# A recommendation tower on one core: which table rows are fetched by one-hot matrix products, and how two PSUM banks take turns

## The chip, the cores and the metric

One core of a Trainium2 chip runs the whole program. The metric is device time in microseconds (us), lower is better. Engines are called as the profile calls them: PE is TensorE, PEld its weight loads, DVE VectorE, ACT ScalarE, POOL GpSimd, SP SyncE. An SPq or POOLq row is that engine's DMA issuing.

## The reference

2048 samples, 26 id columns, 26 embedding tables of 128 floats a row (1000, 1250, 12500 or, once, 125000 rows). Per sample the 26 fetched rows and one dense vector give all pairwise dot products, and three dense layers follow:

```
e  = stack([tbl_0[ids[:,0]], ..., tbl_25[ids[:,25]]], axis=1)     # 2048 x 26 x 128
sd = einsum('bfd,bd->bf', e, dense); ss = einsum('bfd,bgd->bfg', e, e)
z  = concat([dense, sd, upper triangle of ss (325 pairs)], axis=1)
h  = relu(concat([z, dense], 1) @ W_top1 + b_top1)                 # 607 -> 512
h  = relu(h @ W_top2 + b_top2)                                     # -> 256
y  = h @ W_top3                                                    # -> 1
```

## The kernel before, in words

The batch is cut into 16 tiles of 128 samples. Buffers that alternate by tile have an index u (0 or 1). Feature 0 is the dense vector, features 1 to 26 are the tables' rows (feature f comes from table f-1). All engines run the same order of tiles; tiles 0, 1, 14 and 15 are written out, 2 to 13 are a loop over pairs (`over_tiles`).

**Fetching.** Five "hot" features, all of tables of 1000 rows, are not gathered. Each table is loaded once to SBUF as 8 chunks of 125 rows (`SPq L274`) and split into three bf16 parts whose sum is the float value (`split`, L414, L419 on DVE, L490 on ACT). Per tile DVE compares the ids with the row numbers and writes a one-hot matrix (`make_onehot`, L363), and PE multiplies: 5 features x 8 chunks x 3 parts = 120 products (L586). The other 21 "cold" features are gathered by POOL, one indirect DMA each (L306), into `rows[u]`, and turned by PE transposes (L597), in six groups of up to four features.

**Two PSUM banks.** Products and transposes write `tp[0]` or `tp[1]`, up to four features at a time. DVE empties bank 0 and ACT empties bank 1 into `feats[u]` (L336 and L490). Groups 0, 2, 4 go to bank 1 and 1, 3, 5 to bank 0; the hot features 15, 18 go to bank 0 and 22, 23, 25 to bank 1. A copy whose features are not evenly spaced is done in several pieces (`copy_features`).

**A tile on PE** (t from 2 to 13): the one-hot products of tile t+1; the transposes of tile t, between which the four chunks of layer 1 of tile t-2 stand, after groups 0, 1, 3 and 5 (`LAYER1_AFTER`); then `gram_wait` for the last copies; then the dot products of tile t (the gram, L613, 64 instructions in four halves), with layer 2 (L635) and layer 3 (L648) of tile t-2 in between. DVE and ACT copy the grams out, and SP's DMAs pack them for layer 1. POOL may gather tile t+2 when DVE has staged its ids (`next_rows`), which is after the transposes of tile t.

**Tile 0** has the transposes first and then waits for all five splits (`split[2]`) before its 120 products.

Of the kernel before, what the change touches and what calls it, by code (L numbers as in the profile page):

```python
# [10 lines left out]
def hot_features(table_rows):  # L32

    return [1 + i for i, n in enumerate(table_rows) if n == 1000][-5:]


def build(nc, io):
# [17 lines left out]
    V, K = 1000, 125  # L55
    CH = V // K
    hot = hot_features([io[f"tbl_{i}"].shape[0] for i in range(FIELDS)])
    HOT = len(hot)
    HA = 2
    hot_of = (hot[:HA], hot[HA:])  # L60

    cold = [f for f in range(1, NF) if f not in hot]
    groups = [cold[i:i + 4] for i in range(0, len(cold), 4)]
    assert len(groups) == 6 and HOT == 5 and V <= 2048

# [3 lines left out]
    GROUPS_OF = ((1, 3, 5), (0, 2, 4))  # L69
    BANK_OF = (1, 0, 1, 0, 1, 0)  # L70
    EACH = len(GROUPS_OF[0])

    def group_turn(t, i):

        at = GROUPS_OF[BANK_OF[i]].index(i)
        if isinstance(t, int) and t < 2:
            return at if t == 0 else EACH + 2 + at
        return 2 + (EACH + 1) * t + at - (isinstance(t, int) and t == TILES - 1)

    def onehot_turn(t):  # L80

        if isinstance(t, int) and t < 3:
            return (EACH, EACH + 1, 2 * EACH + 2)[t]
        return 1 + (EACH + 1) * (t - 1)

# [21 lines left out]
    LAYER1_AFTER = (0, 1, 3, 5)  # L107
    LAYER1_AFTER_LAST = (0, 1, 2, 2)

    SHARES = ((0, 2), (2, 3), (3, CH))  # L110
# [16 lines left out]
    with ctx:  # L127
# [8 lines left out]
        rows = [sb(f"rows{u}", [P, NF * D]) for u in range(2)]  # L136
        dense = sb("dense", [P, TILES * P])
        ident = sb("ident", [P, P])
        table = sb("table", [K, HOT * CH * D])
        parts = [sb(f"table_part{i}", [K, HOT * CH * D], bf16) for i in range(3)]  # L140
        row_of = sb("row_of", [P, CH], i32)
        row_of16 = sb("row_of16", [K, CH * P], fp16)
        hot_ids = [sb(f"hot_ids{u}", [K, HOT * P], i32) for u in range(2)]
        hot_ids16 = sb("hot_ids16", [K, HOT * P], fp16)
        onehot = sb("onehot", [K, CH * HOT * P], bf16)
        feats = [sb(f"feats{u}", [P, P * PAD]) for u in range(2)]
        dots = [sb(f"dots{u}", [PAD, (NF - 1) * P]) for u in range(2)]
# [24 lines left out]
        table_loaded = [sem(f"table_loaded{s}") for s in range(HOT)]  # L172
        weights_loaded = sem("weights_loaded")
# [3 lines left out]
        split = [sem(f"split{i}") for i in range(3)]  # L177
        split_rest = sem("split_rest")
# [5 lines left out]
        hot_ids16_ready = sem("hot_ids16_ready")  # L184
        tiles_begun = sem("tiles_begun")
        gathered = [[sem(f"gathered{u}_{i}") for i in range(len(groups))] for u in range(2)]
        tp_ready = [sem(f"tp_ready{b}") for b in range(2)]
        tp_copied = [sem(f"tp_copied{b}") for b in range(2)]
        onehot_ready = sem("onehot_ready")
# [56 lines left out]
        def table_of(tensor, s):  # L246
            return tensor[:, s * CH * D:(s + 1) * CH * D]
# [8 lines left out]
        def load_hot_ids(eng, u, t):  # L256
            eng.dma_start(hot_ids[u][:, :], io["hot_ids"][bass.ds(t, 1), :].partition_broadcast(K)) \
               .then_inc(hot_ids_loaded[u], 16)
# [7 lines left out]
        def _(sp):  # L266
# [32 lines left out]
        def _(pool):  # L299
            def gather(u, k, t):  # L300
# [3 lines left out]
                for i, group in enumerate(groups):  # L304
                    for f in group:
                        pool.indirect_dma_start(  # L306
                            rows[u][:, f * D:(f + 1) * D], None, io[f"tbl_{f - 1}"][:, :],
# [43 lines left out]
        def _(dve):  # L351
# [5 lines left out]
            def make_onehot(u, t, first, last):  # L357

                if first == 0:

                    dve.wait_ge(hot_ids16_ready, t + 1)
# [40 lines left out]
            def next_rows(u, t):  # L402
                if there(t + 2):

                    stage_rows(u, t + 2)
# [371 lines left out]
```

## Time and profile before

| | |
|---|---|
| time, median of 3 runs | 462.15 us (461.85 to 463.97) |
| span of the profiled execution, first to last instruction | 460.1 us |
| mean granted TensorE clock, share of full | 0.967 |
| busy: PE / POOL / DVE / ACT | 372.8 / 331.1 / 212.3 / 186.2 us |

The profile gives the span of its one execution and no device time of its own; the span is 2.05 us under the median of the runs. Busy time sums what an engine did; an idle time with a releaser behind an arrow says what ended it. "PEclk" is the granted clock of the stretch, in tenths on the page and as a share in the windows (1.00 is 2.4 GHz).

### The profile page before, as it was taken

Reading aid. Unit: us, or ns where it says so; the run is one execution under the profiler, and the core shown is the slowest. Engines: PE = TensorE matmul, PEld = TensorE weight load, DVE = VectorE, ACT = ScalarE, POOL = GpSimd, SP = SyncE. Lnnn points to the kernel's source line nnn. Section 1 sums busy time; section 2 is a strip of 40 time slices with the busy share of each in tenths; the row PEclk is TensorE's granted clock in tenths of the full one; section 3 lists DMA queues with packets and bytes.
Section 4 is the critical chain, followed back from the end, with each engine's and each line's share of the span. In section 5 each row is a group of like instructions: output and inputs, shape, how many; then the busy total and the mean of one; then the engine's idle time right before and its main releaser. Section 6 shows DMA issues by size and latency. Waiting matters only on the chain.

```text
span 460.1 us, 10211 instructions
## 1 busy us (share of the span) xinstructions
PE 372.8 (81%) x4082; PEld 360.3 (78%) x4082; DVE 212.3 (46%) x440; ACT 186.2 (40%) x329; POOL 331.1 (72%) x347
## 2 busy tenths in 40 slices
PE   0100798889999999999796979989698987979597
PEld 0100598889999999999795979989597987969496
DVE  5142455266463737373634535373453734325152
ACT  1033334245444444544352533444244533435241
POOL 6777777787777777777777777777777777777510
PEclk9999999999999999999998997999799998989889
DMA  3477323232323232324232332423223232222200
GB/s 102 149 219 210 94 75 95 54 82 62 91 60 90 58 91 57 93 55 94 53 91 57 69 78 55 96 54 93 55 64 84 56 92 56 66 56 60 56 7 12
DMA packets 28648, 36.09 MB, mean 78 GB/s; under 512 B 8914, under 2 KB 20520, under 8 KB 28503
## 3 DMA queue, kind: packets, MB, share of 16 engines
q0 software_dynamic: 10880, 22.08, 20.4%
q1 hardware_dynamic: 15931, 9.29, 7.1%
q10 hardware_dynamic: 1820, 4.48, 2.8%
q8 instruction: 12, 0.20, 0.2%
q14 instruction: 5, 0.04, 0.0%
HBM read 32.73 MB, written 0.01 MB: 71 GB/s over the span
## 4 chain that ended last, share of the span: by engine, by line
POOL 57%; issue 22%; PE 8%; SPq 5%; DMA 4%; DVE 3%; ACT 0%; POOLq 0%
POOL rows L306 57%; DMA table<-in_tbl 4%; SPq L274 4%; PE gp L613 3%; PE tp L586 1%; DVE feats L336 1%; SPq L277 1%; PE tp L597 1%; PE h2p L635 1%; PE gp L736 1%; PE h1p L625 1%; DMA rows<-in_tbl,idx 1%; DVE table_part L419 1%; DVE table L414 0%; ACT table_part L490 0%
## 5 line engine op out<-in xcount | busy, mean ns | idle before, releaser
L306 POOL DMA_INDIRECT rows<-in_tbl,idx x336 | 328.0, 976 | 104.2 <-issue 101.8
L613 PE MATMUL gp<-feats 128*123 128x104 f32 x1024 | 123.8, 279 | 2.8 <-ACT feats L490 1.6
L613 PEld LDWEIGHTS gp<-feats 128*123 128x123 f32 x1024 | 119.9, 196 | 4.0 <-issue 3.1
L336 DVE COPY feats<-tp 128x256 f32<-128x256 f32 (+2 forms) x80 | 49.7, 654 | 156.2 <-PE tp L586 84.1
L597 PE MATMUL tp<-ident,rows 128*128 128x128 f32 x336 | 57.3, 293 | 78.1 <-DMA rows<-in_tbl,idx 47.3
L490 ACT ACTIVATE feats<-tp 128x512 f32<-128x512 f32 (+2 forms) x96 | 64.7, 741 | 138.0 <-PE tp L597 81.3
L586 PE MATMUL tp<-onehot,table_part 125*128 125x128 bf16 x1920 | 112.2, 221 | 3.4 <-DVE onehot L363 2.8
L586 PEld LDWEIGHTS tp<-onehot,table_part 125*128 125x128 bf16 x1920 | 110.8, 99 | 4.0 <-issue 2.3
L490 ACT ACTIVATE dots<-gp 27x208 f32<-27x208 f32 x128 | 78.7, 615 | 75.2 <-PE gp L613 74.5
L597 PEld LDWEIGHTS tp<-ident,rows 128*128 128x128 f32 x336 | 39.6, 148 | 88.3 <-issue 66.4
L327 DVE COPY dots<-gp 27x208 f32<-27x208 f32 x128 | 76.8, 600 | 43.4 <-PE gp L613 42.4
L363 DVE TENSOR_TENSOR onehot<-hot_ids,row_of 125x640 bf16<-125x640 f16 x128 | 55.5, 483 | 3.8 <-ACT hot_ids L490 3.8
L625 PE MATMUL h1p<-z,w1z 126*128 126x128 f32 x360 | 53.2, 286 | 0.0
L625 PEld LDWEIGHTS h1p<-z,w1z 126*128 126x128 f32 x360 | 48.1, 202 | 0.0
L635 PE MATMUL h2p<-h,w 128*128 128x128 f32 x248 | 32.4, 286 | 0.3 <-DVE h L473 0.3
L635 PEld LDWEIGHTS h2p<-h,w 128*128 128x128 f32 x248 | 30.7, 201 | 0.4 <-DVE h L473 0.4
L623 PE MATMUL h1p<-dense,w1d 128*128 (+1 forms) x120 | 24.2, 285 | 0.0
L505 ACT ACTIVATE h<-h1p,b 128x128 f32<-128x128 f32 x60 | 17.1, 368 | 13.2 <-PE h1p L625 12.0
L490 ACT ACTIVATE table_part<-table 125x1024 bf16<-125x1024 f32 x10 | 10.1, 1050 | 28.1 <-DMA table<-in_tbl 27.7
L623 PEld LDWEIGHTS h1p<-dense,w1d 128*128 128x128 f32 x120 | 19.7, 205 | 0.0
L414 DVE TENSOR_TENSOR table<-table,table_part 125x1024 f32<-125x1024 f32 x5 | 6.2, 1235 | 24.2 <-ACT table_part L490 24.2
L392 DVE TENSOR_SCALAR h<-h2p,b 128x128 f32<-128x128 f32 x30 | 9.1, 346 | 12.8 <-PE h2p L635 12.8
(35 smaller groups left out, 69.4 us busy)
## 6 DMA issues: line engine op xcount, KB each, us to landing
rows<-in_tbl,idx POOLq DMA_INDIRECT x336
hot_ids<-in_hot_ids ACTq DMA_DIRECT2D x14, 312.5 KB
table<-in_tbl SPq DMA_DIRECT2D x5, 500.0 KB
dense<-in_dense_by_tile SPq DMA_DIRECT2D x1, 1024.0 KB, 7.8
hot_ids<-in_hot_ids SPq DMA_DIRECT2D x2, 312.5 KB
z<-dots SPq DMA_DIRECT2D x16, 39.0 KB
w<-in_W_top SPq DMA_DIRECT2D x1, 512.0 KB
z<-dots SPq DMA_DIRECT2D x16, 30.0 KB
```

The costliest lines, as they stand in the source:

```text
L274: sp.dma_start(table_of(table, s).rearrange("k (c d) -> k c d", c=CH), io[f"tbl_{f - 1}"].rearrange("(c k) d -> k c d", k=K)).then_inc(tab ...
L306: pool.indirect_dma_start(rows[u][:, f * D:(f + 1) * D], None, io[f"tbl_{f - 1}"][:, :], bass.IndirectOffsetOnAxis(idx[u][:, f - 1:f], 0)) ...
L327: last = copy(dst[0:NF, h * HALF:(h + 1) * HALF, :, j], src[j * PAD:j * PAD + NF, :, j * (NF - 1):(j + 1) * (NF - 1)])
L336: last = copy(dst[:, f:f + (n - 1) * step + 1:step, :], src[:, at:at + n, :])
L363: made = dve.tensor_tensor(onehot[:, c * HOT * P:(c + 1) * HOT * P].rearrange("k (s b) -> k s b", b=P), hot_ids16[:, :].rearrange("k (s b) ...
L490: return act.activation(dst, src, ACT.Copy)
L586: last = pe.matmul(tp[b][:, s * P:(s + 1) * P], part[:, at:at + D], onehot[:, hots:hots + P], start=c == 0 and i == 0, stop=c == CH - 1 an ...
L597: last = pe.transpose(tp[b][:, m * P:(m + 1) * P], rows[u][:, f * D:(f + 1) * D], ident[:, :])
L613: last = pe.matmul(gp[h % 2][0:P - PAD + NF, c * P:c * P + PER * (NF - 1)], feats[u][:, b * PAD:(b + PER - 1) * PAD + NF], batch[:, b:b + ...
L623: pe.matmul(out, w1d[:, c * P:(c + 1) * P], dense[:, bass.ds(t * P, P)], start=True, stop=False)
L625: last = pe.matmul(out, w1z[0:zrows[q], q * N1 + c * P:q * N1 + (c + 1) * P], z[u][0:zrows[q], q * P:(q + 1) * P], start=False, stop=q == ...
L635: last = pe.matmul(out, w2[:, q * N2 + c * P:q * N2 + (c + 1) * P], h1[:, q * P:(q + 1) * P], start=q == 0, stop=q == C1 - 1)
```

## The change

- Seven hot features, not five: 22, 23, 24, 25 in one group and 9, 15, 18 in another. Feature 24 comes from a table of 1250 rows (10 chunks). That makes 58 chunks and 174 products a tile. 19 cold features are left, in five groups.
- The seven groups of a tile take the two banks strictly in turn (`bank_and_turn`), so a group changes its bank from tile to tile, and with it the engine that empties it. The four layer 1 chunks stand after cold groups 0, 1, 2 and 3; the last cold group has none behind it.
- A table load is two DMAs, 112 and 13 partitions, into room in `dots` and `stage`; the ids of the hot features are loaded to 128 partitions.
- The one-hot matrix is made by a comparison with a per-partition number (`tensor_scalar`) over the features of one group and chunk: 18 instructions a tile in place of 8. The converted ids are double-buffered.
- Tile 0 has its groups in an order of its own, and its products wait for their own feature's split.

```diff
-    return [1 + i for i, n in enumerate(table_rows) if n == 1000][-5:]
+HOT_GROUPS = ((22, 23, 24, 25), (9, 15, 18))
+COLD_GROUPS = ((1, 2, 3, 4), (5, 6, 7, 8), (10, 11, 12, 13), (14, 19, 20, 21), (16, 17, 26))
+K = 125
...
+    EACH = NC + NH
+    def bank_and_turn(u, k, t, kind, i):
+        if kind == "cold":
+            special = {0: (0, 1, 3, 5, 6)[i], 1: EACH + NH + i, TILES - 1: NH + EACH * (TILES - 1) + i}
+            c = EACH * u + NH + NH + i
+        else:
+            special = {0: (2, 4)[i], 1: EACH + i, 2: EACH + NH + NC + i}
+            c = EACH * u - EACH + NH + i
+        if isinstance(t, int) and t in special:
+            return special[t] % 2, special[t] // 2
+        return c % 2, EACH * k + c // 2
...
-    LAYER1_AFTER = (0, 1, 3, 5)
+    LAYER1_AFTER = (0, 1, 2, 3)
...
-                sp.dma_start(table_of(table, s).rearrange("k (c d) -> k c d", c=CH),
-                             io[f"tbl_{f - 1}"].rearrange("(c k) d -> k c d", k=K)).then_inc(table_loaded[s], 16)
-                if s == 2:
+                for k0, k1 in ((0, 112), (112, K)):
+                    sp.dma_start(staged[s][k0:k1].rearrange("k (c d) -> k c d", d=D), rows_by_chunk[k0:k1]) \
+                      .then_inc(table_loaded[s], 16)
+                if s == 3:
...
-                    made = dve.tensor_tensor(
-                        onehot[:, c * HOT * P:(c + 1) * HOT * P].rearrange("k (s b) -> k s b", b=P),
-                        hot_ids16[:, :].rearrange("k (s b) -> k s b", b=P),
-                        row_of16[:, c * P:(c + 1) * P].rearrange("k (s b) -> k s b", s=1).to_broadcast([K, HOT, P]),
-                        ALU.is_equal)
+                    made = dve.tensor_scalar(onehot[g][:, to:to + n * P],
+                                             hot_ids16[u][:, at + lo * P:at + (lo + n) * P],
+                                             row_of32[0:K, c:c + 1], None, ALU.is_equal)
...
             def tile0(u, k, t):          # DVE
+                for s in range(4):
+                    split_step(s)
+                empty_cold(copy, dve, 0, 0, 0, 0, 0)
+                for s in range(4, HOT + 1):
+                    split_step(s)
+                for g in range(NH):
+                    empty_hot(copy, dve, 0, 0, 0, 0, g)
+                    make_onehot(g, 1, 0, 1, 0, ends_of[g])
+                for i in range(1, NC):
+                    empty_cold(copy, dve, 0, 0, 0, 0, i)
...
+            SHARES = ((0, 0, 3), (0, 3, 6), (0, 6, ends_of[0]), (1, 0, 4), (1, 4, ends_of[1]))
```

`split_step(s)` on DVE subtracts the first part of table s (after ACT made it, and so after the table landed) and then makes the third part of table s-1. A DVE share of the one-hot matrix of tile t+2 stands behind each cold group of tile t.

Three places show how instructions move. First PE, the end of a tile in the loop. L597 (before) is a transpose, L623 and L625 a layer 1 chunk, L613 the gram. Before:

```order
L595 REGISTER_ALU
L597 MATMUL tp<-ident,rows 128x128 x4
L594 REGISTER_ALU
L597 MATMUL tp<-ident,rows 128x128
L623 MATMUL h1p<-dense,w1d 128x128
L625 MATMUL h1p<-z,w1z 128x128 x3
L602 REGISTER_ALU
L603 REGISTER_ALU
L608 REGISTER_ALU
L613 MATMUL gp<-feats 123x104 x8
```

Now, with L645 the transpose, L674 and L676 the chunk, L664 the gram:

```order
L645 MATMUL tp<-ident,rows 128x128 x4
L674 MATMUL h1p<-dense,w1d 128x128
L676 MATMUL h1p<-z,w1z 128x128 x3
L642 REGISTER_ALU
L620 REGISTER_ALU
L645 MATMUL tp<-ident,rows 128x128 x3
L651 REGISTER_ALU
L655 REGISTER_ALU
L659 ISA
L664 MATMUL gp<-feats 123x104 x8
```

The last chunk has moved ahead of the last transposes, so nothing stands between these and the gram, which waits for their copy.

Second DVE, the same loop, first tile of the pair, from the hot features' copy to the gram's. Before (L336 empties a bank, L363 makes one-hot columns, L355 stages ids):

```order
L336 COPY feats<-tp 128x2x128
L342 REGISTER_ALU
L336 COPY feats<-tp 128x4x128
L361 REGISTER_ALU
L363 TENSOR_TENSOR onehot<-hot_ids,row_of 125x640 x2
L342 REGISTER_ALU
L336 COPY feats<-tp 128x2x128 x2
L363 TENSOR_TENSOR onehot<-hot_ids,row_of 125x640
L342 REGISTER_ALU
L336 COPY feats<-tp 128x128
L355 ISA
L355 COPY idx<-ids_all 128x26
```

Now (L344 empties, L383 makes; the rows between the third bank copy and the last):

```order
L344 COPY feats<-tp 128x4x128
L373 ISA
L383 TENSOR_SCALAR onehot<-hot_ids_0,row_of 125x512 x6
L351 REGISTER_ALU
L344 COPY feats<-tp 128x4x128
L383 TENSOR_SCALAR onehot<-hot_ids_0,row_of 125x512 x2
L383 TENSOR_SCALAR onehot<-hot_ids_0,row_of 125x128 x2
L383 TENSOR_SCALAR onehot<-hot_ids_0,row_of 125x384 x4
L351 REGISTER_ALU
L344 COPY feats<-tp 128x2x128
L344 COPY feats<-tp 128x128
```

In such a tile 14 one-hot instructions now stand ahead of the last cold group's copy, where 3 stood ahead of it before.

Third PE's tile 0 and 1. Before:

```order
L597 MATMUL tp<-ident,rows 128x128 x21
L586 MATMUL tp<-onehot,table_part 128x128 x120
L613 MATMUL gp<-feats 123x104 x32
L586 MATMUL tp<-onehot,table_part 128x128 x120
L597 MATMUL tp<-ident,rows 128x128 x21
```

Now (L634 is the one-hot product):

```order
L645 MATMUL tp<-ident,rows 128x128 x8
L634 MATMUL tp<-onehot,table_part 128x128 x102
L645 MATMUL tp<-ident,rows 128x128 x4
L634 MATMUL tp<-onehot,table_part 128x128 x72
L645 MATMUL tp<-ident,rows 128x128 x7
L664 MATMUL gp<-feats 123x104 x32
L634 MATMUL tp<-onehot,table_part 128x128 x174
```

The products of tile 0 are split in two and stand among the transposes.

## Rows read from the trace of the kernel before

**Rows 1.** The page: granted clock in 40 slices; the chain that ended last

```profile
PEclk9999999999999999999998997999799998989889
...
POOL 57%; issue 22%; PE 8%; SPq 5%; DMA 4%; DVE 3%; ACT 0%; POOLq 0%
```

**Rows 2.** Page, costliest groups: count, busy us, mean ns, idle before and releaser

```profile
L306 POOL DMA_INDIRECT rows<-in_tbl,idx x336 | 328.0, 976 | 104.2 <-issue 101.8
...
L586 PE MATMUL tp<-onehot,table_part 125*128 125x128 bf16 x1920 | 112.2, 221 | 3.4 <-DVE onehot L363 2.8
...
L363 DVE TENSOR_TENSOR onehot<-hot_ids,row_of 125x640 bf16<-125x640 f16 x128 | 55.5, 483 | 3.8 <-ACT hot_ids L490 3.8
...
L414 DVE TENSOR_TENSOR table<-table,table_part 125x1024 f32<-125x1024 f32 x5 | 6.2, 1235 | 24.2 <-ACT table_part L490 24.2
```

**Rows 3.** Windows, gram start to gram start: length, busy (instructions), PEclk, DMA share, GB/s

```profile
111.49:133.74 22.25, 21.93 (x256) 21.50 (x256) 12.39 (x28) 10.98 (x22) 16.76 (x19) 1.00 0.31 75
...
178.26:200.51 22.25, 21.93 (x255) 21.49 (x256) 12.31 (x27) 11.14 (x22) 17.07 (x18) 1.00 0.31 76
```

**Rows 4.** Timeline of PE, one such tile: start, length, what, count

```profile
120.44 6.86 PE L586 MATMUL tp<-onehot,table_part 125*128 125x128 bf16 x120
127.14 0.61 PE L597 MATMUL tp<-ident,rows 128*128 128x128 f32 x4
127.58 0.39 PE L623 MATMUL h1p<-dense,w1d 128*128 x2
...
128.48 0.60 PE L597 MATMUL tp<-ident,rows 128*128 128x128 f32 x4
...
131.68 0.85 PE L597 MATMUL tp<-ident,rows 128*128 128x128 f32 x5
...
133.74 1.94 PE L613 MATMUL gp<-feats 128*123 128x104 f32 x16 [0.32 <-ACT feats L490]
...
142.68 6.86 PE L586 MATMUL tp<-onehot,table_part 125*128 125x128 bf16 x120
```

**Rows 5.** Timeline, same tile: bank copies of ACT and DVE

```profile
132.32 1.08 ACT L490 ACTIVATE feats<-tp 128x384 f32<-128x384 f32 x2 [0.77 <-PE tp L597]
...
130.99 1.10 DVE L336 COPY feats<-tp 128x256 f32<-128x256 f32 x2
```

**Rows 6.** Timeline of PE, two later tiles

```profile
249.19 1.11 PE L597 MATMUL tp<-ident,rows 128*128 128x128 f32 x4 [3.61 <-DMA rows<-in_tbl,idx]
...
252.47 1.95 PE L613 MATMUL gp<-feats 128*123 128x104 f32 x16
...
279.09 3.48 PE L613 MATMUL gp<-feats 128*123 128x104 f32 x16
```

**Rows 7.** Timeline, start of the program: SP's queue, ACT, then PE to the first gram

```profile
1.93 17.78 SPq L274 DMA_DIRECT2D table<-in_tbl  x3
...
37.89 2.00 ACT L490 ACTIVATE table_part<-table 125x1024 bf16<-125x1024 f32 x2 [6.50 <-DMA table<-in_tbl]
...
43.96 2.00 ACT L490 ACTIVATE table_part<-table 125x1024 bf16<-125x1024 f32 x2 [4.07 <-DMA table<-in_tbl]
...
53.12 9.20 PE L586 MATMUL tp<-onehot,table_part 125*128 125x128 bf16 x120 [0.62 <-ACT feats L490]
63.01 7.12 PE L613 MATMUL gp<-feats 128*123 128x104 f32 x64 [0.68 <-DVE feats L336]
...
```

**Rows 8.** Windows at the start: table load with gathers; the same with the dense load

```profile
12.00:18.00 6.00, 1.09 (x4) 0.72 (x4) 0.58 (x2) 0.21 (x1) 4.77 (x5) 1.00 0.49 157
24.00:30.00 6.00, 0.00 (x0) 0.00 (x0) 2.36 (x2) 1.74 (x3) 4.78 (x5) 1.00 0.90 269
```

**Rows 9.** Timeline of PE: the last tile's gram

```profile
436.23 8.73 PE L613 MATMUL gp<-feats 128*123 128x104 f32 x64 [0.51 <-DVE feats L336]
```

**Rows 10.** Timeline: a gather beside the one-hot work; a one-input DVE cast

```profile
132.01 1.21 POOL L306 DMA_INDIRECT rows<-in_tbl,idx  x1 [0.30 <-issue]
...
4.23 1.20 DVE L383 CAST row_of<-row_of 125x128 f16<-125x128 int32 x7
```

More of the change, by code:

```diff
@@ L51, in build @@
     assert TILES % 2 == 0 and TILES >= 6 and D == P
[L55 to L84, printed above, removed]
+    rows_of = {f: io[f"tbl_{f - 1}"].shape[0] for group in HOT_GROUPS for f in group}
+    chunks_of = {f: -(-n // K) for f, n in rows_of.items()}
@@ new lines, in build @@
+    assert all(n % K == 0 and n <= 1250 for n in rows_of.values())
+    hot = [f for group in HOT_GROUPS for f in group]
+    cold = [f for group in COLD_GROUPS for f in group]
+    assert sorted(hot + cold) == list(range(1, NF))
+    HOT, NH, NC = len(hot), len(HOT_GROUPS), len(COLD_GROUPS)
+    CH = min(chunks_of.values())
+    CHMAX = max(chunks_of.values())
+    ends_of = [max(chunks_of[f] for f in group) for group in HOT_GROUPS]
+    table_at, columns = {}, 0
+    for f in hot:
+        table_at[f] = columns
+        columns += chunks_of[f] * D
@@ L90, in build, with of_tile @@
+    def of_tile(t, u, k):
+        return 1 - u, k + u, t + 1
     pieces, c, row = [], 0, 0
@@ L550, in tile @@
                 place_dense(u, t)
-                if not first and there(t + 2):
+                if first:
+                    convert_ids(1, 1, 3)
+                elif there(t + 2):
                     convert_ids(u, k + 1, t + 2)
-                for n, i in enumerate(GROUPS_OF[1]):
-                    if n == EACH - 1 and not there(t + 1):
+                for i in range(NC):
+                    if i == NC - 2 and not there(t + 1):
                         relu1(t - 2)
-                    copy_group(copy, act, u, t, i)
+                    empty_cold(copy, act, 1, u, k, t, i)
@@ new lines, in onehot_products @@
+            def onehot_products(u, k, t, g):
+                group = HOT_GROUPS[g]
+                b, turn = bank_and_turn(u, k, t, "hot", g)
+                pe.wait_ge(onehot_ready[g], t + 1)
+                bank_free(b, turn)
+                for s, f in enumerate(group):
+                    if isinstance(t, int) and t == 0:
+                        pe.wait_ge(split[2], hot.index(f) + 1)
+                    for c in range(chunks_of[f]):
+                        rows_at, hots = table_at[f] + c * D, onehot_at(g, s, c)
+                        for i, part in enumerate(parts):
+                            last = pe.matmul(tp[b][:, s * P:(s + 1) * P], part[:, rows_at:rows_at + D],
+                                             onehot[g][:, hots:hots + P], start=c == 0 and i == 0,
+                                             stop=c == chunks_of[f] - 1 and i == 2)
@@ L765 @@
                                          kind="ExternalInput").ap()
-    hot = hot_features([inputs[f"tbl_{i}"].shape[0] for i in range(inputs["ids"].shape[1])])
+    hot = [f for group in HOT_GROUPS for f in group]
     hot_ids = np.asarray(inputs["ids"])[:, [f - 1 for f in hot]].reshape(P, batch // P, len(hot)).transpose(1, 2, 0)
```

300 lines of the change are left out of this document (167 added, 133 removed).

## The prediction, made before the changed kernel ran

> **What bounds the kernel now.** I read the page's chain first: over half of it is POOL, the rest mostly POOL's issue gaps [rows 1]. A gather takes 0.976 us and 0.31 us of issue: 432.2 us for 336, 1.286 us each, 27.0 us for the 21 of a tile [rows 2]. Then the distance from gram to gram. Four tiles in the middle of the run take 22.25 us each, with PE busy 21.93 of it: there PE is the bound, because it started late and the gathers had run ahead [rows 3]. Later PE waits 3.61 us for gathered rows and the distance is 26.6 us (252.47 to 279.09) [rows 6]. So the kernel has three stretches: a head of 63.0 us until the first gram [rows 7], some tiles at PE's pace, the rest at POOL's.
>
> The head is table loading. SP is held 17.78 us in issuing three loads. The fourth and fifth table reach ACT 6.07 us apart (37.89 and 43.96), the first products start at 53.12 and the first gram at 63.01 [rows 7].
>
> **The change: POOL.** 19 gathers a tile are 19 x 1.286 = 24.4 us. All 304 end at 3.7 + 304 x 1.286 = 395 us, if nothing holds them, against about 434 now. If PE kept up, its last gram would start near 397 and not at 436.23 [rows 9].
>
> **The change: PE's tile.** I take the 22.25 us of the PE-bound tiles and add.
> - 54 more products. The 120 of a tile take 6.70 us (120.44 to 127.14), 0.0558 us each [rows 4]: +3.01.
> - From the first transpose to the gram it is now 6.60 us (127.14 to 133.74), with five transposed features behind the third chunk and the fourth chunk behind those. Now it is four times a group and a chunk, 1.34 us each (127.14 to 128.48), then three transposes, 0.33 (four take 0.44, 127.14 to 127.58) [rows 4], and then the last copy with nothing to cover it. What that costs is read in the same tile: ACT starts 0.20 us after the fourth of the transposes from 131.68, copies for 1.08 us, and the gram starts 0.34 us after that (133.40 to 133.74) [rows 4, 5]. The last group's copy is of three features in two pieces, about 0.86 us by that row's 1.08 for four in two. So 5.36 + 0.33 + 0.20 + 0.86 + 0.34 = 7.09 us: +0.49.
> - Small waits of groups for their bank, and DVE in every second tile (below): I add 0.15.
>
> 22.25 + 3.01 + 0.49 + 0.15 = **25.9 us**, which is above POOL's 24.4. PE becomes the bound of every tile, and the gathers saved on POOL are paid for by products on PE. Against the 26.6 us of now that is only 0.7 us a tile, and the tiles that ran at 22.25 us get 3.6 us slower.
>
> **The change: one-hot work on DVE.** It matters now, because in every second tile 14 of its instructions stand ahead of the copy for which the gram waits. The trace has no such instruction. Bounds: the two-input form takes 0.48 us for 640 columns [rows 2], by which 512 columns are 0.39; a one-input cast of 128 columns takes 0.171 [rows 10], which is a floor. I take 0.22 for 512, 0.19 for 384 and 0.12 for 128, near the cast, since one tensor is read and not two. From the start of tile t's transposes, with each group 1.34 us after the last: DVE has copied group 0 at 1.7, waits for converted ids until about 2.3, makes six (1.3) until 3.6, copies group 2 until 4.7, makes eight (1.4) until 6.1, and copies the last group, ready at 5.9, 0.2 late. So the cover just holds. With 0.39 for 512 the same copy is about 2 us late every second tile, +1.0 us a tile, 12 us in all. The Trainium skill ("VectorE: DVE Perf Modes", section on the perf-mode tier table) has a one-source 16-bit operation at up to four elements a cycle where a two-source one gets two. By it 512 columns would be 0.13 us beside the fixed part, at the lower bound, and the sum would not change, as the group is not ready earlier.
>
> **The change: the head.** While a 125-partition load ran beside the gathers the DMA engines were busy 0.49 of the time at 157 GB/s; with the dense load, 128 partitions, beside it 0.90 at 269 [rows 8], 299 at full share. The gathers take 51 of that (64 KB each 1.286 us), 248 GB/s are left. In front of the fifth table's arrival lie four loads of hot ids (1.83 MB, two of them now issued early by ACT), tables of 34 chunks (2.18 MB), the rest of the ids and dense (1.23 MB) and the fifth table itself (0.51 MB): 5.75 MB, 23.2 us, which I count from 2.7, a little after SP issues the first table at 1.93 [rows 7]: 25.9 us. "DMA: Bandwidth & Descriptors" of the Trainium skill (section on why a DMA increments its semaphore by 16) says that the number of DMA engines is the largest divisor up to 16 of the outer dimension: 5 for 125, 16 for 112. By it alone a table would land in 5/16 of its 6.07 us, which is 1.9 us, near the 2.0 us of my rate.
>
> From there the chain is on DVE: ACT's first part (1.0 us), then on DVE one subtraction and six more of these steps at 1.22 us [rows 2] with 0.8 of waits, 10.5 us in all; the copy of the first hot group (1.1, with its semaphore 1.4); 72 products of the second hot group, 4.0 us at full clock and 6.5 with the slow start that the 9.20 us for 120 products show [rows 7]; then copy (1.0), eight one-hot instructions (1.5), which stand ahead of the last cold copy, and that copy (1.0): the first gram starts 21.9 us after the fifth table, at **47.8 us**. It was at 63.0. Bounds: with tables at once, DVE's own work (one-hot 3.5, splits 17.8, copies) still puts it at 41; with 204 GB/s for the loads it is 54.
>
> **The sum, gram to gram.**
> - First gram 47.8.
> - To tile 1's gram: gram 7.12 [rows 7], products 9.71 (174 of them), transposes 5.9 (no layer 1 between them, so each waits for its bank's copy and for DVE's one-hot shares), products 9.71: 32.5.
> - To tile 2's: 7.1 + 9.7 + 7.1 = 23.9.
> - To tile 14's: 12 x 25.9 = 310.8.
> - To tile 15's, which has no products before it: gram and layers 8.94 (133.74 to 142.68) [rows 4], transposes 2.1, layer 1 3.6 (a chunk is 1.34 - 0.44), layer 2 1.8 with 1.5 for the relu in front, last copy 1.4: 19.3.
> - The rest: now 460.1 - 436.23 = 23.9. The last gram takes 8.73 us, not 7.12 [rows 7, 9], after idle time and at a lowered clock [rows 1]; with PE busy before it that comes back: 22.5.
>
> 47.8 + 32.5 + 23.9 + 310.8 + 19.3 + 22.5 = 456.8 against the span of 460.1; with the 2.05 us by which the median of the runs lies over the span, **458.9 us**. Hidden and costed at nothing: the larger id conversion on ACT (256 columns more, beside the second hot group or the first cold one), two more tables' weight loads behind them in SP's queue (24 us of issuing small loads, done near 56, wanted by DVE at about 65), and POOL, which has 1.5 us to spare in a tile. If the weights came 10 us late, DVE would hold tile 1's copies for about that time.
>
> **Rivals.**
> - *The last copy costs less than I say* (the waits overlap, the copy is quicker), so the tile is 25.1 us: 12 x 0.8 = 10 us less, 449. For it: the row of the gram puts just 0.32 us of idle time to the copy [rows 4]. Against: that was behind a chunk, and the 0.20, 1.08 and 0.34 us are read directly. 0.14.
> - *One-hot work is slow on DVE*, the other side. At 0.39 us for 512 columns 471; at one column a cycle, as the copy of a bank goes (1.10 for 512 columns in two [rows 5]), each of the 14 costs 0.6, the gram waits 3 us a tile and it is near 500. It decides from about 0.25 us for 512 columns. 0.10.
> - *The gathers are held by it.* A gather took 1.21 us, not 0.94, beside one-hot work [rows 10]. If a gather were shut out for all of the 3.5 us a tile, POOL would need 27.9 us a tile and bound it again: 16 x 27.9 + 30 = 477. "SBUF — State Buffer" of the Trainium skill (section on its two separate sides) says that a DVE operation in a two-port mode locks GpSimd out for all of its time, which would do that if the gathers always met it. Against: the stretch so far is 0.5 us a tile. 0.05.
> - *The head does not shorten*, because three times the requests at once are not served faster: first gram at 57 or later, 468 and up. 0.09.
> - *The clock.* If the 1.4 us idle in each tile lowered the granted clock as at 279.09, where 16 instructions of the gram took 3.48 us and not 1.94 [rows 4, 6], that is +1.5 us a tile: 477. Against: waits of about half a microsecond in each tile left it at 1.00 [rows 3]. 0.06.
> - My forecast 0.55, own range 453 to 465; 0.01 for the rest.
>
> **Numbers.** This kernel's measurement tells 0.5%, 2.3 us, from no change. Of my forecast's 0.55 I put 0.30 below 459.8, 0.20 within and 0.05 above 464.5. Faster: 0.30 + 0.14 = 0.44. Slower: 0.05 + 0.10 + 0.05 + 0.09 + 0.06 = 0.35. Same: 0.21. The range takes in the short stall and the two-input price: 449 to 472.
>
> **What would show it.** In the changed kernel's profile: first gram between 43 and 54 us; gram to gram 25.9 us in all tiles from 2 to 14; PE idle before each gram about 1.4 us, released by a bank copy; no wait for gathered rows after tile 1; POOL idle between tiles waiting for staged ids; granted clock 1.00 throughout. Wrong if gram to gram is under 25 or over 27 us, or if the fifth table lands after 31 us.

## The result: slower by 1.3%

| | before | changed |
|---|---|---|
| time, median of 4 runs | 462.71 us (461.85 to 463.97) | 468.70 us (467.42 to 470.28) |
| ratio, 95% interval | | 1.0127 (1.0097 to 1.0157) |
| profiled execution: its time, its span | span 460.1 us | 469.22 us, span 467.4 us |
| mean granted TensorE clock | 0.967 | 0.974 |

The range, 449 to 472 us, holds the time. The forecast of 458.9 us and of "faster" was wrong by 9.8 us and by its sign.

The page of the changed kernel: busy time, granted clock in 40 slices and the chain that ended last, which answer to [rows 1].

```profile
PE 406.8 (87%) x4914; PEld 400.8 (86%) x4914; DVE 243.1 (52%) x597; ACT 182.2 (39%) x317; POOL 297.7 (64%) x315
...
PEclk9997898999999999999999989999999989999999
...
PE 77%; DVE 8%; SPq 5%; issue 4%; ACT 3%; DMA 2%; ACTq 0%; DVEq 0%
```

The gathers in the groups of lines (columns as in [rows 2]):

```profile
L314 POOL DMA_INDIRECT rows<-in_tbl,idx x304 | 294.6, 969 | 127.8 <-issue 88.7 <-DVE idx L366 39.1
```

POOL is off the chain, where it had 57% of it. PE has 77%. POOL waited 39.1 us for staged ids, so it has time to spare, as forecast. What went wrong is on PE, and the windows from gram to gram show it (columns as in [rows 3]).

```profile
108.91:134.60 25.69, 24.48 (x307) 24.28 (x308) 13.39 (x37) 10.36 (x18) 17.94 (x19) 1.00 0.28 75
134.60:161.08 26.48, 24.49 (x307) 24.28 (x308) 14.54 (x37) 10.43 (x22) 17.96 (x19) 1.00 0.26 72
161.08:188.41 27.33, 26.12 (x307) 25.91 (x308) 13.52 (x38) 10.37 (x18) 17.96 (x19) 0.94 0.25 69
188.41:214.78 26.37, 24.48 (x307) 24.28 (x308) 14.37 (x37) 10.48 (x22) 17.94 (x19) 1.00 0.27 72
```

Nearly the same four lengths come three times (25.69, 26.48, 27.33, 26.37; then 25.70, 26.48, 27.33, 26.37; then 25.70, 26.48, 27.34 and 25.54). PE does the same work in each: 24.48 us busy in three, but 26.12 in the third, at a granted clock of 0.94. So two things repeat. Every second length is some 0.7 us longer than the first at the same busy time, which is a wait, and after every second one of those waits the clock is lower and the next length grows by 1.6 us. PE's timeline, the gram at the start of each tile and what follows the slow one:

```profile
134.60 1.94 PE L664 MATMUL gp<-feats 128*123 128x104 f32 x16 [1.21 <-ACT feats L515]
...
158.60 0.49 PE L645 MATMUL tp<-ident,rows 128*128 128x128 f32 x3
161.08 2.56 PE L664 MATMUL gp<-feats 128*123 128x104 f32 x16 [1.99 <-DVE feats L344]
163.43 3.02 PE L686 MATMUL h2p<-h,w 128*128 128x128 f32 x16
166.29 3.58 PE L664 MATMUL gp<-feats 128*123 128x104 f32 x32
...
188.41 1.94 PE L664 MATMUL gp<-feats 128*123 128x104 f32 x16 [1.21 <-ACT feats L515]
...
214.78 1.94 PE L664 MATMUL gp<-feats 128*123 128x104 f32 x16 [1.88 <-DVE feats L344]
```

The waits alternate with the engine that empties the last cold group: 1.21 us where it is ACT, 1.9 to 2.0 us where it is DVE. Behind the wait of 1.99 us the first 16 instructions of the gram took 2.56 us and layer 2 stretched too. From the start of the gram to the gram's next part it is 5.21 us (161.08 to 166.29), and 3.58 us in the tiles at full clock: 1.6 us lost to the clock. Behind the wait of 1.88 us nothing was lost.

DVE in the stretch ahead of that gram: six one-hot instructions, then (behind the third cold group's copy) eight more, and the last group's copy.

```profile
155.33 2.05 DVE L383 TENSOR_SCALAR onehot<-hot_ids,row_of 125x512 bf16<-125x512 f16 x6 [0.33 <-ACT hot_ids L515]
...
158.21 1.92 DVE L383 TENSOR_SCALAR onehot<-hot_ids,row_of 125x512 bf16<-125x512 f16 x8
...
160.06 0.78 DVE L344 COPY feats<-tp 128x256 f32<-128x256 f32 x2
```

The same place in the next tile, where ACT makes the last copy:

```profile
186.71 0.49 PE L645 MATMUL tp<-ident,rows 128*128 128x128 f32 x3
...
187.24 0.83 ACT L515 ACTIVATE feats<-tp 128x256 f32<-128x256 f32 x2 [1.46 <-PE tp L645]
```

The row of six, each of 512 columns, took 2.05 us, where the prediction had 1.3; the row of eight, shown with the width of its first, took 1.92, where it had 1.4. ACT starts the last copy 0.53 us after the last transposes begin (186.71 to 187.24). DVE started it 1.46 us after (158.60 to 160.06), as it still had one-hot work in front: 0.9 us late, where the prediction allowed 0.2. The wait follows the six from tile to tile: where they took 1.77, 2.05 and 1.94 us (tiles 2, 4 and 6), PE waited 1.61, 1.99 and 1.88 us.

The head. These rows answer to [rows 7]:

```profile
27.66 2.00 ACT L515 ACTIVATE table_part<-dots 125x1024 bf16<-125x1024 f32 x2 [4.06 <-DMA dots<-in_tbl]
...
38.98 5.96 PE L634 MATMUL tp<-onehot,table_part 125*128 125x128 bf16 x72 [5.15 <-DVE feats L344]
...
48.77 8.74 PE L664 MATMUL gp<-feats 128*123 128x104 f32 x64 [1.98 <-issue]
57.35 9.88 PE L634 MATMUL tp<-onehot,table_part 125*128 125x128 bf16 x174
...
73.41 11.50 PE L634 MATMUL tp<-onehot,table_part 125*128 125x128 bf16 x174 [1.86 <-DVE feats L344]
84.75 7.17 PE L664 MATMUL gp<-feats 128*123 128x104 f32 x64
```

The first gram starts at 48.77 us, where it started at 63.01, and the forecast was 47.8. But it took 8.74 us, not 7.12, and one of the two sets of 174 products took 11.50 us, not 9.88. In both the granted clock was lower (0.80 and 0.85 in windows of these stretches).

**Where the 10.6 us between the forecast span (456.8) and the measured one (467.4) are.**

| stretch | forecast | measured | difference |
|---|---|---|---|
| first gram | 47.8 | 48.77 | +1.0 |
| to tile 1's | 32.5 | 35.98 | +3.5 |
| to tile 2's | 23.9 | 24.16 | +0.3 |
| twelve tiles | 310.8 | 316.81 | +6.0 |
| to tile 15's | 19.3 | 19.42 | +0.1 |
| the rest | 22.5 | 22.26 | -0.2 |

Of the 6.0 us, the three tiles with the lowered clock are 3 x 1.6 = 4.9. The six lengths that end with DVE's copy are together 2.3 over 6 x 25.9, and the six that end with ACT's, the clock apart, together 1.2 under. Of the 3.5 us, 3.1 are the clock in the gram (8.58 us from start to start, 7.12 forecast) and in the second set of products (11.34 and 9.71). So the lowered clock is 8.0 of the 10.6 us.

### The profile page after: what moved, and what is told of

Same layout as the page of the kernel before. It is cut to its first block, busy times and chain, and to the rows that moved or that the text cites. A ratio compares the mean times of both kernels' runs of the same rounds, so it can differ in the third digit from the quotient of the medians.

```text
span 467.4 us, 12097 instructions
## 1 busy us (share of the span) xinstructions
PE 406.8 (87%) x4914; PEld 400.8 (86%) x4914; DVE 243.1 (52%) x597; ACT 182.2 (39%) x317; POOL 297.7 (64%) x315
## 4 chain that ended last, share of the span: by engine, by line
PE 77%; DVE 8%; SPq 5%; issue 4%; ACT 3%; DMA 2%; ACTq 0%; DVEq 0%
PE tp L634 33%; PE gp L664 25%; PE h2p L686 7%; PE h1p L676 5%; DVE onehot L383 4%; SPq L282 4%; PE tp L645 4%; DVE feats L344 3%; DMA stage<-in_tbl 2%; PE h1p L674 2%; ACT feats L515 1%; ACT hot_ids L515 1%; PE gp L785 1%; PE h2p L699 0%; SPq L286 0%
## 5 line engine op out<-in xcount | busy, mean ns | idle before, releaser
L314 POOL DMA_INDIRECT rows<-in_tbl,idx x304 | 294.6, 969 | 127.8 <-issue 88.7
L634 PE MATMUL tp<-onehot,table_part 125*128 125x128 bf16 x2784 | 163.0, 222 | 9.6 <-DVE feats L344 7.0
L634 PEld LDWEIGHTS tp<-onehot,table_part 125*128 125x128 bf16 x2784 | 161.6, 100 | 10.4 <-issue 10.4
L664 PE MATMUL gp<-feats 128*123 128x104 f32 x1024 | 122.1, 277 | 22.7 <-DVE feats L344 12.4
L664 PEld LDWEIGHTS gp<-feats 128*123 128x123 f32 x1024 | 116.9, 192 | 25.8 <-issue 25.8
L344 DVE COPY feats<-tp 128x512 f32<-128x512 f32 (+2 forms) x80 | 55.1, 734 | 132.8 <-PE tp L634 98.2
L515 ACT ACTIVATE feats<-tp 128x512 f32<-128x512 f32 (+2 forms) x80 | 56.7, 770 | 163.0 <-PE tp L634 103.0
L383 DVE TENSOR_SCALAR onehot<-hot_ids,row_of 125x512 bf16<-125x512 f16 (+2 forms) x288 | 77.2, 336 | 5.9 <-ACT hot_ids L515 5.6
L645 PE MATMUL tp<-ident,rows 128*128 128x128 f32 x304 | 47.3, 277 | 24.0 <-DMA rows<-in_tbl,idx 21.4
L645 PEld LDWEIGHTS tp<-ident,rows 128*128 128x128 f32 x304 | 35.3, 143 | 25.4 <-issue 19.4
L676 PE MATMUL h1p<-z,w1z 126*128 126x128 f32 x360 | 50.0, 274 | 0.0
L676 PEld LDWEIGHTS h1p<-z,w1z 126*128 126x128 f32 x360 | 45.0, 191 | 0.0
L674 PE MATMUL h1p<-dense,w1d 128*128 (+1 forms) x120 | 23.2, 275 | 0.0
L674 PEld LDWEIGHTS h1p<-dense,w1d 128*128 128x128 f32 x120 | 18.1, 191 | 0.0
L515 ACT ACTIVATE table_part<-dots 125x1024 bf16<-125x1024 f32 (+1 forms) x12 | 12.6, 1085 | 11.2 <-DMA dots<-in_tbl 10.5
```

The lines of the kernel that those rows point to most:

```text
L314: pool.indirect_dma_start(rows[u][:, row_at[f] * D:(row_at[f] + 1) * D], None, io[f"tbl_{f - 1}"][:, :], bass.IndirectOffsetOnAxis(idx[u][ ...
L344: last = copy(dst[:, f:f + (n - 1) * step + 1:step, :], src[:, at:at + n, :])
L383: made = dve.tensor_scalar(onehot[g][:, to:to + n * P], hot_ids16[u][:, at + lo * P:at + (lo + n) * P], row_of32[0:K, c:c + 1], None, ALU. ...
L515: return act.activation(dst, src, ACT.Copy)
L634: last = pe.matmul(tp[b][:, s * P:(s + 1) * P], part[:, rows_at:rows_at + D], onehot[g][:, hots:hots + P], start=c == 0 and i == 0, stop=c ...
L645: last = pe.transpose(tp[b][:, m * P:(m + 1) * P], rows[u][:, row_at[f] * D:(row_at[f] + 1) * D], ident[:, :])
```

## The experiments

Experiments 1 to 4 ran on one chip beside 22 runs of the kernel before (462.67 us), 5 to 7 on another beside 13 (463.74 us). Ratios are to the kernel before on the same chip. Two theories stood at the start. **A**: DVE's one-hot work makes the last copy late in every second tile, and the idle time lowers the clock, so that both go when the wait is short. **B**: the uncovered copy as such costs most.

### 1. Cover for the last copy

The fourth chunk of layer 1 goes behind the last cold group.

```
-    LAYER1_AFTER = (0, 1, 2, 3)
+    LAYER1_AFTER = (0, 1, 2, 4)
```

> The changed kernel with the fourth layer 1 chunk behind the last cold group, as before the change. Theory A (the wait before the gram is the uncovered copy, and in every second tile also a DVE that is late by its one-hot work): tiles whose last group ACT empties go from 25.7 us gram to gram to about 24.9; tiles whose last group DVE empties stay near 26.4, since DVE is busy with one-hot work when the group is ready whatever PE does meanwhile. In all 460 to 464 us. Theory B (only the missing cover counts): every tile gains 0.9 us and the time is 454 to 457 us.

Measured: 458.37 us (457.13 to 461.67), ratio to before 0.9906 (0.9872 to 0.9941), span 456.1. PE's grams in this kernel:

```profile
133.63 1.94 PE L664 MATMUL gp<-feats 128*123 128x104 f32 x16 [0.34 <-ACT feats L515]
...
159.89 1.94 PE L664 MATMUL gp<-feats 128*123 128x104 f32 x16 [1.28 <-DVE feats L344]
...
184.83 1.94 PE L664 MATMUL gp<-feats 128*123 128x104 f32 x16 [0.33 <-ACT feats L515]
```

The lengths are 26.26 and 24.94 us in turn. The ACT tiles lose their wait but for 0.34 us, and the DVE tiles keep 1.28: the lateness of DVE is there, as theory A has it. The time came out below A's range (and above B's), as no tile had a lowered clock after the head (all slices of the page's clock row from the seventh on read 9). Each of these DVE tiles still has 14 one-hot instructions ahead of its last copy, so these by themselves do not lower the clock.

### 2. DVE's one-hot shares behind the last copy

The two shares that stood between the third and the last copy, in the tiles of the loop and after it, go behind the last one. Nothing covers the last copy here.

```
+                    for j in ((i,) if first else ((0,), (1,), (), (), (2, 3, 4))[i]):
+                        g, c0, c1 = SHARES[j]
```

> The changed kernel with DVE's one-hot shares 2 and 3 moved behind the copy of the last cold group. Theory A: PE's wait before the gram is 1.2 us in all tiles and not 2.0 in every second; the clock, which falls behind every second one of the long waits, stays up. 6 x 0.8 + 3 x 1.6 = 10 us less than the changed kernel: 459 us. If the clock falls regardless, 464 us. Theory B (DVE's work is not what PE waits for): 468 us, unchanged.

Measured: 459.89 us (458.61 to 462.25), ratio 0.9932 (0.9913 to 0.9952), span 459.1.

```profile
135.51 1.94 PE L665 MATMUL gp<-feats 128*123 128x104 f32 x16 [1.36 <-ACT feats L516]
...
161.08 1.94 PE L665 MATMUL gp<-feats 128*123 128x104 f32 x16 [1.08 <-DVE feats L344]
...
186.77 1.94 PE L665 MATMUL gp<-feats 128*123 128x104 f32 x16 [1.21 <-ACT feats L516]
```

25.57 and 25.69 us in turn, with the copy still uncovered. This is near the tile that the prediction computed (25.9), and the time is 1 us from the forecast's: with the one-hot work out of the way of the last copy, the changed kernel loses 8.8 us (468.70 to 459.89) and the falls of the clock in the tiles. In the head the gram still took 8.74 us.

### 3. Work for PE in the wait

Four needless products of the identity stand between the last transposes and the wait for their copy. They write a gram bank that is free and is overwritten. DVE's order is that of the changed kernel.

```
+                if behind and there(t + 1):
+                    pe.wait_ge(gram_copied_dve, HALVES * t + 1)
+                    pe.wait_ge(gram_copied_act, HALVES * t + 1)
+                    for _ in range(4):
+                        pe.matmul(gp[0][:, 0:P], ident[:, :], ident[:, :], start=True, stop=True)
```

> The changed kernel with four needless matmuls of the identity (0.9 us of PE work, overwritten by the gram) while PE waits for the last copy, in tiles 2 to 14. They fit in the wait, so they cost nothing. If the idle time is what lowers the clock, the granted clock is 1.00 in all tiles, the three slow grams of tiles 4, 8 and 12 are gone and the time is 5 us less, 463 to 464 us, with gram to gram otherwise unchanged. If the clock falls for another reason, the slow grams stay and the time is 468 us or more.

Measured: 460.22 us (457.99 to 463.17), ratio 0.9951 (0.9929 to 0.9974), span 457.6.

```profile
132.72 1.94 PE L664 MATMUL gp<-feats 128*123 128x104 f32 x16
...
158.59 1.97 PE L664 MATMUL gp<-feats 128*123 128x104 f32 x16 [0.49 <-DVE feats L344]
...
184.09 1.94 PE L664 MATMUL gp<-feats 128*123 128x104 f32 x16
```

More work for PE and 1.7% less time than the changed kernel (0.9951 / 1.0127 = 0.983). No tile had a lowered clock, with DVE's one-hot work in its old place: what goes with the falls is idle time of PE ahead of the gram, not that work as such.

It gave more than was expected: the tiles themselves are 25.50 and 25.87 us, and not 25.69 and 26.4. PE is busy 25.4 us of each, so the four products took 0.9 us, and with the idle time that is left (0 and 0.49) this is 0.3 to 0.6 us less than the old waits of 1.21 and 1.99. The trace has two reasons. DVE was less late:

```profile
156.71 0.49 PE L645 MATMUL tp<-ident,rows 128*128 128x128 f32 x3
...
157.75 0.78 DVE L344 COPY feats<-tp 128x256 f32<-128x256 f32 x2
```

It starts the last copy 1.04 us after the transposes begin, not 1.46, as the same six one-hot instructions took 1.73 us here and not 2.05. And the gram starts 0.1 us after the end of the copy and not 0.2 to 0.3; why was not tried. So there are two differences in this run: without the four products the wait would have been about 1.4 to 1.5 us (an estimate: 1.99 less 0.6, or 1.06 for the products' row and 0.49), and in tile 2 of the changed kernel a wait of 1.61 us did not lower the clock. How much of the recovery is the products' own is not shown.

### 4. Both, and a version that beats both kernels

Layer 1's chunk covers the last copy, and DVE makes the one-hot shares behind the first group (one), behind the last (two) and behind the last gram copy (two).

```
-    LAYER1_AFTER = (0, 1, 2, 3)
+    LAYER1_AFTER = (0, 1, 2, 4)
...
+                    for j in ((i,) if first else ((0,), (), (), (), (1, 2))[i]):
...
+                    elif h == HALVES - 1 and there(t + 2):
+                        for j in (3, 4):
+                            g, c0, c1 = SHARES[j]
+                            make_onehot(g, u, k + 1, t + 2, c0, c1)
```

> The changed kernel with the fourth chunk behind the last cold group and with DVE's one-hot work moved: one share behind the first group, two behind the last, two behind the last gram copy. Theory A: gram to gram 24.8 us in every tile (T phase 6.2 us where it is 7.1 to 7.8), clock 1.00: 12 x 1.6 + 1 us less than the changed kernel, 447 to 450 us. POOL needs 24.4 us a tile, so it does not bound yet. Theory B (gathers, not PE, set the pace once PE is quicker): 455 us and waits for gathered rows.

Measured: 450.04 us (448.42 to 452.15), ratio 0.9719 (0.9689 to 0.9748): 2.8% faster than before, 4.0% faster than the changed kernel (0.9719 / 1.0127 = 0.960), and at the upper edge of theory A's 447 to 450.

```profile
132.13 1.94 PE L669 MATMUL gp<-feats 128*123 128x104 f32 x16 [0.34 <-ACT feats L520]
...
156.95 1.94 PE L669 MATMUL gp<-feats 128*123 128x104 f32 x16 [0.30 <-DVE feats L344]
```

And two of its windows:

```profile
132.13:156.95 24.82, 24.52 (x308) 24.31 (x308) 14.35 (x36) 10.08 (x20) 18.61 (x20) 1.00 0.29 77
156.95:181.87 24.92, 24.59 (x308) 24.30 (x308) 13.59 (x38) 11.13 (x21) 18.91 (x19) 1.00 0.27 76
```

PE is busy 24.5 of 24.8 us. The gathers, from the groups of lines:

```profile
L314 POOL DMA_INDIRECT rows<-in_tbl,idx x304 | 302.3, 994 | 101.4 <-issue 90.1 <-DVE idx L366 11.3
```

POOL's wait for staged ids fell from 39.1 to 11.3 us. 19 gathers at 0.994 and 0.296 us of issue are 24.5 us: it is 0.3 us a tile from being the bound.

### 5. The kernel before with spread table loads

Each table load as two DMAs of 112 and 13 partitions, nothing else of the change.

```
+                for k0, k1 in ((0, 112), (112, K)):
+                    sp.dma_start(table_of(table, s)[k0:k1].rearrange("k (c d) -> k c d", c=CH),
+                                 io[f"tbl_{f - 1}"].rearrange("(c k) d -> k c d", k=K)[k0:k1]).then_inc(table_loaded[s], 16)
```

> The kernel before with one part of the change: each of its five table loads is two DMAs, of 112 and 13 partitions. The head: the first gram, at 63.0 us before, comes when five tables at about 2 us each and the dense load have landed and been split, 10 to 15 us earlier. But POOL's gathers already started at 3.7 us and set the end, so theory A says that the time hardly changes: 460 to 463 us, the head's gain is waited away on gathered rows. Theory B (a shorter head is a shorter kernel): 448 to 452 us.

Measured: 462.84 us (461.05 to 465.12), ratio 0.9986 (0.9964 to 1.0009): no change. Its first gram and its last gather:

```profile
49.02 7.12 PE L614 MATMUL gp<-feats 128*123 128x104 f32 x64 [0.68 <-DVE feats L337]
...
433.23 0.94 POOL L307 DMA_INDIRECT rows<-in_tbl,idx  x1 [0.30 <-issue]
```

The first gram came 14 us sooner (49.02, 63.01 before [rows 7]), and the last gather at 433.23, where the trace of before has it at 432.84. All of the 14 us went into waits of PE for gathered rows. The head's gain is worth nothing while POOL sets the end. What it is worth in the changed kernel was not tried.

### 6. The kernel before with the per-partition comparison

One-hot columns of 640 by `tensor_scalar`, in place of the two-tensor form, nothing else.

```
-                    made = dve.tensor_tensor(
...
+                    made = dve.tensor_scalar(onehot[:, c * HOT * P:(c + 1) * HOT * P], hot_ids16[:, :],
+                                             row_of32[0:K, c:c + 1], None, ALU.is_equal)
```

> The kernel before with its one-hot comparison made by the per-partition form alone (640 columns in one instruction, eight a tile, as before). Gathers set its pace, so the time is 462 to 463 us if the new form does not hold the gathers; 0.36 us an instruction against 0.48. If the form shuts POOL out, gathers stretch and the time is 466 us or more.

Measured: 456.46 us (455.62 to 458.46), ratio 0.9848 (0.9821 to 0.9875): 1.5% faster, a miss. The gathers' and the one-hot group of this kernel, by line:

```profile
L306 POOL DMA_INDIRECT rows<-in_tbl,idx x336 | 323.2, 962 | 104.7 <-issue 101.8 <-DVE idx L355 2.9
...
L363 DVE TENSOR_SCALAR onehot<-hot_ids,row_of 125x640 bf16<-125x640 f16 x128 | 43.5, 390 | 4.6 <-ACT hot_ids L485 4.6
```

The comparison is 0.39 us and not 0.48 [rows 2], on an engine that isn't the bound. But the gathers' sum is 323.2 and not 328.0 us [rows 2]: in the kernel before 26 gathers took over 1.1 us (the longest 2.25, at 94.45 in its trace), and here 7. As POOL sets the end, what these save comes off the total. The last gather starts at 428.47, 4.4 us sooner, and the span is 3.5 us shorter (456.6 and 460.1). The rest of the 7.3 us between the medians isn't explained by this profile, whose execution (458.46 us) was the slowest of the four. Nor is it shown that the two-tensor form as such stretches gathers: in the small kernels of 8 they took 0.94 to 0.95 us beside it, but for the first of a stretch.

### 7. The changed kernel with the two-tensor comparison

> The changed kernel with the two-tensor comparison of before, everything else as changed. 512 columns take about 0.40 us by 0.48 for 640, so in every second tile DVE is another 0.5 to 1 us later with the last copy than with the new form: 474 to 478 us. If it is no slower than the changed kernel (468 us), the new form brought nothing.

```
-                    made = dve.tensor_scalar(onehot[g][:, to:to + n * P],
...
+                    made = dve.tensor_tensor(
```

Measured: 474.60 us (473.36 to 475.26), ratio 1.0241 (1.0209 to 1.0274).

```profile
164.37 2.12 PE L668 MATMUL gp<-feats 128*123 128x104 f32 x16 [2.22 <-DVE feats L344]
```

The wait of the DVE tiles is 2.2 us, and the clock fell in four of the six, where it fell in three. So the new comparison is worth 1.1% in this kernel (1.0241 / 1.0127 = 1.011), though it isn't as cheap as was taken. Together with 5 this sizes the parts: all of the change but the comparison costs 2.6% against the spread loads alone (1.0241 / 0.9986), and the comparison gives 1.1% back.

### 8. The price of one comparison

Three small kernels, which compute none of the reference, have DVE make one-hot comparisons back to back, alone and beside gathers. The first:

> The disputed instruction by itself; nothing of the reference is computed. 16 per-partition comparisons of 512 columns and 16 two-tensor comparisons of 640 columns with POOL idle, then 16 of each while POOL gathers. Theory A (the instruction costs 0.22 us or a little more alone, and waits for gathers when they run): 0.22 to 0.27 us from start to start alone and 0.32 to 0.36 beside gathers; the two-tensor form 0.41 both times. Theory B (it is simply slower than I took it): the same 0.27 to 0.34 both times.

```profile
1.76 4.29 DVE L73 TENSOR_SCALAR alone_scalar<-hot_ids,row_of 125x512 bf16<-125x512 f16 x16
5.97 6.51 DVE L78 TENSOR_TENSOR alone_tensor<-hot_ids,row_of 125x640 bf16<-125x640 f16 x16
12.63 4.76 DVE L73 TENSOR_SCALAR beside_scalar<-hot_ids,row_of 125x512 bf16<-125x512 f16 x16
```

512 columns take 0.268 us alone (4.29 / 16), and 0.30 beside gathers (4.76 / 16), less than theory A's 0.32 to 0.36 and within B's range. The two-tensor form takes 0.41 us alone. The prediction had 0.22. The second varies the width:

> This kernel computes none of the reference. It has DVE make runs of 16 one-hot comparisons by a per-partition number, of 512, 128, 384 and 896 columns, first with nothing else running, then beside gathers. At 512 columns one took 0.268 us alone. Theory A (a fixed part of about 0.135 us and four columns a cycle): 128 columns 0.17, 384 columns 0.23, 896 columns 0.37 us from start to start, so that fewer and wider instructions would help. Theory B (two columns a cycle and almost nothing fixed): 128 columns 0.07, 384 columns 0.20, 896 columns 0.47 us, so that the width of an instruction is all that counts. Beside gathers each is expected 0.03 to 0.07 us longer by both.

From the starts of the stretches, one took 0.16 us at 128 columns, 0.23 at 384 and 0.37 at 896. Theory A of this pair holds: a fixed part of about 0.13 us and 0.27 us for each 1,000 columns. At these prices the 14 instructions ahead of the last copy would take 3.4 us alone (6 and 2 of 512 columns, 2 of 128, 4 of 384). The prediction had 2.7, and in the changed kernel they took 4.0 (2.05 + 1.92). So about half of the miss is the instruction itself, and half what ran beside it. Then the trace had something unexpected:

```profile
33.70 9.12 POOL L60 DMA_INDIRECT rows<-in_tbl,ids_all  x1 [0.30 <-issue]
```

A gather that started among the comparisons of 384 columns lasted until 0.8 us after the last of 896. The third looked for what decides that:

> This kernel computes none of the reference. In the run before, a gather that started in a stretch of comparisons of 384 and 896 columns took 9.12 us and ended 0.8 us after the last of them, while gathers beside comparisons of 512 columns took 0.94 to 1.08 us. Here DVE makes five stretches of back-to-back one-hot comparisons of about 10 us each beside ten gathers: per partition with 128, 384, 512 and 896 columns, then of two tensors with 640. Theory A (the form with one source holds the gathers, whatever its width, and 512 went free by its phase): a gather of about 9 us in each of the first four stretches, none in the fifth. Theory B (the width decides): a held gather beside 384 and 896 columns alone, free ones beside 128, 512 and the two-tensor form. Theory C (any DVE work may hold a gather that starts at the wrong moment): a held one in the fifth stretch too.

```profile
17.56 9.34 DVE L80 TENSOR_SCALAR of<-hot_ids,row_of 125x384 bf16<-125x384 f16 x40 [4.55 <-DMA rows<-in_tbl,ids_all]
32.68 10.57 DVE L80 TENSOR_SCALAR of<-hot_ids,row_of 125x512 bf16<-125x512 f16 x34 [5.79 <-DMA rows<-in_tbl,ids_all]
47.30 9.52 DVE L80 TENSOR_SCALAR of<-hot_ids,row_of 125x896 bf16<-125x896 f16 x26 [4.05 <-DMA rows<-in_tbl,ids_all]
```

The rows are DVE's stretches of 384, 512 and 896 columns. No gather was held in any of the five stretches, so all three theories missed: the gathers took 0.94 to 0.99 us beside 128, 512 and two-tensor work (the first of a stretch up to 1.08), up to 1.07 beside 384 and up to 1.15 beside 896. In this run the width went with who pays for the meeting. At 384 and 896 columns DVE kept its pace (0.234 and 0.366 us each) and the gather stretched; at 512 the gather kept its own and DVE went from 0.268 to 0.31 us (10.57 / 34). But width alone does not set the price: the same six of 512 columns took from 1.67 to 2.10 us from tile to tile of experiment 2, and how they meet the gathers was not varied. The held gather stays unexplained, but it isn't an accident of small kernels. Experiment 4's kernel has one of over 2 us in five tiles; DVE's shares behind the gram copy and the gather beside them:

```profile
117.39 1.88 DVE L383 TENSOR_SCALAR onehot<-hot_ids,row_of 125x384 bf16<-125x384 f16 x8
117.76 2.32 POOL L314 DMA_INDIRECT rows<-in_tbl,idx  x1 [0.30 <-issue]
```

It too ended 0.8 us after the last comparison (119.27 to 120.08).

## Why the prediction was wrong

- **POOL no longer the bound: right.** There is no wait for gathered rows in the tiles of the loop, and POOL was idle for staged ids.
- **PE's products: right.** 174 take 9.71 us, as worked out.
- **The uncovered copy: right.** The wait it leaves is 1.21 us, from the start of the last transposes to the gram 1.70 us (186.71 to 188.41), and the forecast had 0.33 + 0.20 + 0.86 + 0.34 = 1.73.
- **The head: right within its range.** The fifth table reached ACT at 27.66 (forecast 25.9, wrong above 31) and the first gram came at 48.77 (47.8). The table was 1.8 us late, of which 1.0 us is left at the gram.
- **The step that failed is the price of a one-hot instruction.** It was taken as 0.22 us for 512 columns, near the one-input cast, between ends of 0.171 and 0.39. It is 0.268 alone and up to 0.34 in the kernel (six in 2.05 us). The prediction said that it decides from about 0.25, and it did: the last copy of every second tile was 0.9 us late, not 0.2. Experiment 2 shows it, since without that work in front the forecast's tile comes out and the time is 8.8 us less, of the 9.8 us that the forecast missed.
  The rule of "VectorE: DVE Perf Modes" in the Trainium skill (section on the perf-mode tier table), four elements a cycle for a one-source 16-bit operation, is the prediction's estimate of 0.13 us for 512 columns, 0.26 for 1,000, and the measured slope of 0.27 agrees.
  What was too small was the part that doesn't depend on the width, 0.13 us where the values taken have 0.09, and the gathers beside it were not priced in. This is about half of the miss each.
- **The second failure, the clock, is the larger in size, and in the tiles hangs on the first.** The sum had it at nothing (1.00 throughout), and as a rival it had a chance of 0.06, at 1.5 us in each tile. What came is between: 1.6 us in three of twelve tiles, and 3.1 us in the head. The argument against it (waits of 0.3 us in each tile left the clock at 1.00) says nothing of 1.4 us. That such waits leave the clock alone came true, up to 1.36 us in experiment 2, but was not known. But the late copy made them 1.9 to 2.0 us, and there it fell after every second one. The longer wait by itself is 0.8 us in every second tile, 0.4 us a tile; the clock adds the same again (4.9 us over twelve). The 3.1 us of the head hang on neither: there the clock fell in experiment 2 too, in the first gram.
- **The rival on the other side** had the mechanism (one-hot work slow on DVE) and 471 us at 0.39 us for 512 columns. Measured was 468.7 at 0.34. It had 0.10, which was too little: the value that decides lay 0.03 us above the value taken, and the upper bound 0.17 above it. That this rival's 471 us comes so near is in part luck, as it had all of its 12 us from a copy 2 us late and none from the clock.

What stays open: why the clock fell in the head. In the changed kernel and in experiment 4 the first gram and the second set of products were slow. In experiment 1 only the gram was:

```profile
50.24 8.73 PE L664 MATMUL gp<-feats 128*123 128x104 f32 x64 [2.17 <-issue]
...
74.55 9.88 PE L634 MATMUL tp<-onehot,table_part 125*128 125x128 bf16 x174 [1.64 <-DVE feats L344]
```

In experiment 3 only the products were:

```profile
49.42 7.10 PE L664 MATMUL gp<-feats 128*123 128x104 f32 x64 [2.10 <-issue]
...
72.13 11.32 PE L634 MATMUL tp<-onehot,table_part 125*128 125x128 bf16 x174 [1.64 <-DVE feats L344]
```

The waits in front are the same to 0.1 us in these two, so their length doesn't settle it.

## What to carry to other kernels

When an estimate stands close to the value from which it decides, give the two sides of that value the chance that the bounds give them, not the chance of the value taken. Look at what else stands in the queue of the engine that must do the last copy before a wait, and put movable work behind that copy: here it moved 1.9% (1.0127 to 0.9932) with no instruction saved. And price a wait of PE twice, by its length and by what the clock may do after it.

## What the runs showed of the hardware

- With four needless products in the wait the granted clock was 1.00 in the tiles where it had fallen to 0.94, and the kernel got 1.7% faster; part of the shorter idle time came from a copy that was less late. In the loop of the changed kernel and its variants waits of 1.61 us or less never lowered it. In the changed kernel it fell behind the three waits of 1.99 us and not behind the two of 1.88 and 1.89; with waits of 2.21 and 2.22 us (experiment 7) it fell behind four of six. So the length alone does not decide, and in the head it did not either.
- With a comparison by a per-partition number in place of the two-tensor form, the gathers of the kernel before took 962 and not 976 ns each, and it became 1.5% faster; the last gather's start accounts for 4.4 of the 7.3 us.
- Of a comparison beside gathers either DVE or the gather got longer. In one run it went by the width of the instruction: 512 columns 0.268 to 0.31 us with the gathers at 0.95, 896 columns unchanged with the gathers at up to 1.15.
